# Later weight loads for the last experts, and in-place sums with moved waits in the last pairs

## The diff under test

The weight groups 5, 6 and 7 are issued by ScalarE at pairs 4, 8 and 13 instead of 3, 5 and 8; pair 13 is the fourth routed one. So that pair 13 and what follows can have code of their own, the loop over the routed pairs starts at pair 16 instead of 14. GpSimd signals the last group as ready inside pair 15 instead of before its first row additions. In the last pairs the sum is written in place over the loaded sums (late_y) instead of into yt, and VectorE no longer waits for earlier additions from yt (s_lst). The combination of the two sums of the last pair (sums_of_last) now comes after hT of the last pair. The waits for the last joins and additions are on SyncE instead of GpSimd.

```diff
--- before.py
+++ after.py
@@ -1429,7 +1429,7 @@
             return 2 * self.par + i
 
 
-    L0, L1 = H0 + 4, H1 - 2
+    L0, L1 = H0 + 6, H1 - 2
 
     def pairs(eng, body):
 
@@ -1447,6 +1447,10 @@
     def rows_of(dram, t):
         return dram[bass.ds(t * P, P)]
 
+    def late_y(pair, i):
+
+        return sums[:, pair.h - H1, i] if pair.summed else yt[:, pair.slot(i)]
+
     def after(eng_wait, s, n):
 
         if not (isinstance(n, int) and n <= 0):
@@ -1459,7 +1463,9 @@
              (2, "b"): (46, 49), (2, "c"): (49, 52), (3, "a"): (52, 53), (3, "b"): (53, 56), (3, "c"): (56, 58),
              (4, "a"): (58, 61), (4, "b"): (61, 64), (4, "c"): (64, 72)}
 
-    WEIGHTS_AT = {0: 2, 1: 3, 2: 4, 3: 5, 5: 6, 8: 7}
+
+    WEIGHTS_AT = {0: 2, 1: 3, 2: 4, 4: 5, 8: 6, H0 + 3: 7}
+    LAST_READY = H0 + 5
 
     def last_units(chain, pair, spot):
 
@@ -1541,7 +1547,13 @@
         pairs(sp, body)
         end = Pair(H2 - 1, (H2 - 1) // 2, (H2 - 1) % 2)
         wait(s_y, 2 * end.h + 1)
-        sp.dma_start(rows_of(SUM[0], end.t[0]), yt[:, end.slot(0)]).then_inc(s_last, 16)
+        sp.dma_start(rows_of(SUM[0], end.t[0]), late_y(end, 0)).then_inc(s_last, 16)
+
+        for n in range(2):
+            wait(s_join[n], 16)
+        wait(s_join[2], 16 * (EARLY // 2))
+        for r in range(4):
+            wait(s_lst[r], 16 * ((LATE // 2 - 1 + (r < 2) * ((LATE // 2 - 1) % 2)) // 2))
         sp.wait_ge(s_last, 32)
 
     def gpsimd(pool):
@@ -1581,7 +1593,7 @@
         chain = heads["gpsimd"](pool, between)
         chain(24, 72)
         pads()
-        for n in range(E // 2):
+        for n in range(E // 2 - 1):
             weights_ready(n)
 
         all_of("x2_stored", "cleared")
@@ -1602,6 +1614,8 @@
         def body(before, pair, following, later):
             if before.exists and before.kind == ROUTED:
                 add_rows(before)
+            if is_at(pair, LAST_READY):
+                weights_ready(E // 2 - 1)
 
         pairs(pool, body)
 
@@ -1625,7 +1639,7 @@
                 wait(s_join[pair.h - H1], 16)
             for i in range(2):
                 wait(s_y, 2 * pair.h + i + 1)
-                pool.dma_start(rows_of(SUM[0], pair.t[i]), yt[:, pair.slot(i)], accum_op=ALU.add).then_inc(s_lst[pair.slot(i)], 16)
+                pool.dma_start(rows_of(SUM[0], pair.t[i]), late_y(pair, i), accum_op=ALU.add).then_inc(s_lst[pair.slot(i)], 16)
 
         wait(s_yp, H1)
         load_sum(1, 2, 2, s_sl[2])
@@ -1641,12 +1655,6 @@
             if m == 2:
                 load_sum(0, LATE // 2 - 1, 0, s_sl0)
             add_late(Pair(H1 + m, (H1 + m) // 2, (H1 + m) % 2))
-        for n in range(2):
-            wait(s_join[n], 16)
-        wait(s_join[2], 16 * (EARLY // 2))
-        for r in range(4):
-            wait(s_lst[r], 16 * ((LATE // 2 - 1 + (r < 2) * ((LATE // 2 - 1) % 2)) // 2))
-
     def scalar(act):
         def x_out(pair):
             for i in range(2):
@@ -1715,7 +1723,7 @@
         end = Pair(H2 - 1, (H2 - 1) // 2, (H2 - 1) % 2)
         act.wait_ge(s_y, 2 * end.h + 2)
         act.sem_inc(s_acg, 1)
-        act.dma_start(rows_of(SUM[0], end.t[1]), yt[:, end.slot(1)]).then_inc(s_last, 16)
+        act.dma_start(rows_of(SUM[0], end.t[1]), late_y(end, 1)).then_inc(s_last, 16)
 
     def vector(dve):
         steps = [0]
@@ -1827,9 +1835,7 @@
             else:
                 dve.wait_ge(s_sl[n], 16)
             for i in range(2):
-
-                dve.wait_ge(s_lst[pair.slot(i)], 16 * (n // 2))
-                dve.tensor_tensor(yt[:, pair.slot(i)], ps_y[:, i], sums[:, n, i], ALU.add).then_inc(s_y, 1)
+                dve.tensor_tensor(late_y(pair, i), ps_y[:, i], sums[:, n, i], ALU.add).then_inc(s_y, 1)
 
         def body(before, pair, following, later):
             if before.exists:
@@ -1858,9 +1864,6 @@
                 tables()
             if before.exists and before.summed:
                 y_sum(before)
-            if is_at(pair, H2 - 1):
-                sums_of_last()
-
         chain = heads["vector"](dve)
         for name in ("parts", "relu"):
             for s, n in done[name]:
@@ -1869,6 +1872,7 @@
         pairs(dve, body)
         end = Pair(H2 - 1, (H2 - 1) // 2, (H2 - 1) % 2)
         hT_out(end)
+        sums_of_last()
         y_sum(end)
 
     def tensor(pe):
```

## The computation

```python
x = x + attention(layernorm(x))
h = layernorm(x).reshape(4096, 512)
scores = sigmoid(h @ router_w.T)
idx = top_k(scores + e_bias, 4)
w = scores[idx] / (sum(scores[idx]) + 1e-20)
for e in range(16):                       # routed experts, width 192
    g, u = split(h @ gate_up[e].T)
    routed += combine[:, e] * (silu(g) * u @ down[e].T)
shared = silu(h @ sg.T) * (h @ su.T) @ sd.T
return x + routed + shared
```

## The kernel as it stood

| what | value |
|---|---|
| time, median of 3 runs | 1960.85 us (1960.29 to 1961.43) |
| profiled execution's own time | 1964.42 us |
| span of the profiled execution | 1962.4 us |
| PE busy | 1878.1 us (96%) |
| DVE, ACT, POOL busy | 52%, 50%, 47% |
| granted TensorE clock, mean | 0.983 |
| chain that ended last | PE 83%, ACT 5%, DMA 4%, DVE 3% |
| a routed pair in the loop, by starts of the first ps_gu matmul (1234.94, 1244.28) | 9.34 us |
| ACT issues groups 2 to 7 at (two loads of 1024 KB each) | 1109.8, 1122.3, 1133.5, 1145.2, 1165.5, 1199.4 us |
| mean DMA share in 1400:1600 | 0.72 |
| the last stores from yt, issued (SyncE, ScalarE) and us to landing | 1948.9 and 1949.5, 6.2 and 6.6 |

### Profiler output for the unedited kernel

The page is one execution under the profiler, slowest core; times in us unless marked ns, Lnnn a source line. Parts: engine busy times, 40 slices in busy tenths (PEclk is TensorE's granted clock), DMA queues, the critical chain, the costliest instruction groups (busy, mean ns, idle before and its releaser), DMA issues.

```text
span 1962.4 us, 34945 instructions
## 1 busy us (share of the span) xinstructions
PE 1878.1 (96%) x9240; PEld 966.9 (49%) x9241; DVE 1024.2 (52%) x1989; ACT 981.8 (50%) x1919; POOL 925.8 (47%) x1131
## 2 busy tenths in 40 slices
PE   6799999999999999999999899999999999999995
PEld 5444445444544454454333454555555555555552
DVE  5667777878788778877887152222112211221111
ACT  3356776677667767776776532323332322232320
POOL 3533566676666766675543550333333333333342
PEclk9799999999999999999999999999999999999998
DMA  6423234534353435333442796677767776776679
GB/s 191 110 67 75 71 94 130 149 102 108 127 153 97 106 128 151 95 97 117 139 160 98 260 363 218 143 143 141 141 143 140 143 142 143 141 143 141 144 161 200
DMA packets 158486, 275.59 MB, mean 140 GB/s; under 512 B 28640, under 2 KB 64736, under 8 KB 155552
## 3 DMA queue, kind: packets, MB, share of 16 engines
q0 software_dynamic: 41392, 106.96, 26.2%
q1 hardware_dynamic: 108688, 147.61, 26.0%
q10 hardware_dynamic: 8288, 19.58, 2.9%
HBM read 143.55 MB, written 136.27 MB: 143 GB/s over the span
## 4 chain that ended last, share of the span: by engine, by line
PE 83%; ACT 5%; DMA 4%; DVE 3%; issue 2%; SPq 1%; POOL 1%; another core or an unknown queue 0%; DVEq 0%; POOLq 0%; ACTq 0%
PE ps_gu L1903 21%; PE ps_pv L1210 12%; PE ps_exp L1197 10%; PE ps_max L1183 9%; PE ps_y L1922 7%; PE ps_misc L1103 5%; PE ps_y L1926 4%; PE ps_x L1882 3%; ACT prob L723 3%; DVE mx L973 2%; PE ps_misc L1128 2%; PE ps_misc L1152 1%; DMA out<-yt 1%; PE ps_misc L1223 1%; PE ps_misc L1074 1%
## 5 line engine op out<-in xcount | busy, mean ns | idle before, releaser
L973 DVE TENSOR_REDUCE mx<-ps_max 128x2 f32<-128x1024 f32 x512 | 618.3, 1220 | 174.7 <-PE ps_max L1183 156.9
L723 ACT ACTIVATE prob<-ps_exp 128x512 f32<-128x512 f32 x1024 | 584.3, 597 | 155.5 <-PE ps_exp L1197 137.2
L1197 PE MATMUL ps_exp<-qs,ks 98*128 98x512 bf16 x1024 | 392.1, 384 | 24.9 <-ACT prob L723 19.9
L1903 PE MATMUL ps_gu<-wts_sb,xT 128*128 x1152 | 402.7, 493 | 0.5 <-issue 0.2
L1599 POOL DMA_INDIRECT out<-yt,idx x72 | 111.9, 1553 | 471.0 <-ACT yt L1672 464.4
L1183 PE MATMUL ps_max<-ks,qs 96*128 96x512 bf16 x1024 | 308.5, 383 | 9.9 <-DVE mx L973 5.1
L1776 DVE COPY hT<-ps_h 128x384 f32<-128x384 f32 x88 | 49.1, 558 | 469.9 <-PE ps_h L1912 397.3
L1903 PEld LDWEIGHTS ps_gu<-wts_sb,xT 128*128 128x128 f32 x1152 | 207.3, 190 | 169.9 <-issue 55.4
L1210 PE MATMUL ps_pv<-prob,vs 128*32 128x512 f32 x2048 | 252.6, 607 | 0.0
L1662 ACT ACTIVATE gs<-ps_gu 128x192 f32<-128x192 f32 x176 | 58.2, 330 | 370.9 <-PE ps_gu L1903 354.4
L1197 PEld LDWEIGHTS ps_exp<-qs,ks 98*128 98x128 bf16 x1024 | 99.6, 98 | 210.9 <-ACT prob L723 92.7
(11 more groups left out here) (191 smaller groups left out, 2150.9 us busy)
## 6 DMA issues: line engine op xcount, KB each, us to landing
xt<-rows_by_expert SPq DMA_DIRECT2D x144, 264.5 KB
dnr_sb<-in_dnr SPq DMA_DIRECT2D x144, 128.0 KB
qk_parts<-parts POOLq DMA_DIRECT2D x112, 120.0 KB, 3.5
qs<-qk_parts SPq DMA_DIRECT2D x64, 192.0 KB, 3.1
wts_sb<-in_wts ACTq DMA_DIRECT2D x12, 1024.0 KB, 8.7
x_sb<-in_x SPq DMA_DIRECT2D x16, 512.0 KB
qs<-qk_parts SPq DMA_DIRECT2D x64, 128.0 KB, 3.0
x_plus_memory<-am SPq DMA_DIRECT2D x16, 512.0 KB
```

Source lines behind the costliest of these rows:

```text
L723: act.activation(prob[:, s, q], ps_exp[:, q % 2], ACT.Exp, scale=SCALE).then_inc(s_exp, 1)
L973: dve.tensor_reduce(mx[:, k % 2, 4 * s + 2 * p:4 * s + 2 * p + 2], ps_max[:, p], AX_X, ALU.max).then_inc(s_maxd, 1)
L1197: pe.matmul(ps_exp[:, q % 2], ks[0:ROWS + MROWS, kk, s * P:(s + 1) * P], qs[0:ROWS + MROWS, kk, q], start=True, stop=True).then_inc(s_sc, 1)
L1903: mm = pe.matmul(ps_gu[:, i, 0:2 * I], xT[:, i, d], w, start=(d == 0), stop=(d == DC - 1))
```

## On the chip

Run time stayed within half a per cent, down by 0.49%.

| | before | changed |
|---|---|---|
| time, median of 6 runs | 1960.57 us (1957.23 to 1962.92) | 1950.9 us (1947.67 to 1954.17) |
| ratio of the times | | 0.9951, 95% interval 0.9941 to 0.9961 |
| span of the profiled execution | 1962.4 us | 1947.2 us |
| granted TensorE clock, mean | 0.983 | 0.987 |

The kernel became 9.7 us faster by the medians (7.6 to 11.6 us by the interval).

A forecast was written before the change was run, and what follows sets the result against it. The prediction took full DMA engines to bound the run-up and the last pairs, and TensorE the middle, at 9.34 us a pair. It summed 1960.85 - 5.0 (run-up) - 1.0 (tail) = 1954.9 us, range 1951.0 to 1960.0.

The forecast's parts named there:

- The run-up: About 1140 to 1205 us: 2.1 MB leave the DMA backlog, xt lands in time; 5.4 us go, 5.0 counted.
- the clock term: Four ps_y matmuls behind the load of xt: 3.39 us at low clock becomes 1.72, 1.7 us gained.
- The middle: Routed pairs, TensorE at 9.34 us a pair: last group loads among row additions, 0 us, at worst 1 or 2.
- the other side: Fourth routed pair: late 2.1 MB stalls TensorE about 8 us, tail gives nothing, 1963.9 us; chance of slower 0.07.
- The order of the last pairs: From 1900 us: last pair's sum some 7 us sooner, but full DMA engines still end near 1956 us.
- The tail as a whole: From 1900 us: 1.0 us gained for VectorE's dropped waits and the waits moved from GpSimd to SyncE together.

The follow-up runs named there:

- the weight part alone: Kernel before with only groups 5, 6, 7 issued at pairs 4, 8, 13, loop from pair 16 and last group signalled in pair 15: 1954.99 us, ratio 0.9970.
- the tail part alone: Changed kernel with groups 5, 6, 7 at pairs 3, 5, 8 again, loop from pair 14 and all groups signalled at once: 1958.48 us, ratio 0.9988.

## Looking back

### Why the prediction was too careful: the run-up held, the closing was missed

The main cause of the gain of 9.7 us is the weight schedule: 2.1 MB of expert weights no longer load in the full queues just ahead of the routed pairs, where TensorE waited for the load of xt. With the weight part alone the kernel takes 1954.99 us, 5.9 us less than before by the ratio (3.5 to 8.2). The second cause is that GpSimd no longer holds the final waits: with these put back on it the changed kernel takes 1953.40 us instead of 1950.9, a ratio of 0.9973 instead of 0.9951.

**The run-up: predicted -5.0 us; the cause was right, the size came out too small.** The prediction took the DMA engines as full around 1180 us (405 GB/s), and reckoned that 2.1 MB of expert weights taken out of the backlog would end 3.7 us of TensorE's idle time at the load of xt, and 1.7 us of slow clock behind it. The run-up, from the second tile's first ps_gu of pair 1 to the first routed ps_gu, fell from 93.44 us to 88.23 us in the changed kernel, and to between 86.16 and 87.70 us in the five others with groups 6 and 7 later. With the weights alone put back it was 93.70 us, with a stall of 5.4 us at that load and the granted clock at 0.50 behind it. The averages, 93.6 us with the groups early and 87.2 us with them later, differ by 6.4 us.

That the first two traces differ by 5.2 us, so near to 5.0, is partly luck: 1.3 us of it is a wait at ps_misc, which only the trace of before has, while TensorE's wait at the load shrank by 2.4 us and did not go. The load did not become 5.2 us shorter in them either (16.81 against 17.21 us), and the queues stayed full (383 GB/s at a share of 1.04). What all eight traces show is that it lands earlier. Counted from the start of the run-up, it landed at 79.0 and 78.5 us with the groups early; with them later it landed at 74.7 to 75.5 us in four traces, and in two TensorE did not wait for it at all. Where the stall shrank to 1.3 us the clock did not fall, and ps_y took 1.72 us. Group 5 has no measurable share: issued at pair 3 as before, it left the time at 1949.85 us.

The Trainium skill says in "TensorE: Matmul & The Clock Gate", Part 1, that the array's clock is gated by how busy TensorE has been. By that rule the clock term comes and goes with the stall, and the traces agree: four matmuls took 3.39 us at a granted clock of 0.62 behind 3.7 us of idle time, and 1.72 us at 1.00 behind 1.3 us.

**The middle: predicted 0 us, at worst 1 or 2, right in its bound.** In the six traces with the last group loaded in the fourth routed pair, the routed pairs take 720.06 to 721.87 us, 720.7 on average; in the two without, 719.93 and 719.81. That is a cost of about 0.8 us. It is no wait for a transfer: TensorE's only waits in these pairs are at issue, 0.4 to 1.4 us in total in the six and 0 and 0.2 us in the two. In the changed kernel it is one of 1.1 us near 1253 us, where the loop begins, so the later start of the loop is the likelier cause, which no run tested alone. The forecast of the other side, 8 us of stalls from the late group, did not occur.

**The order of the last pairs: predicted to be worth almost nothing, and not shown to be worth more.** The prediction said that VectorE and TensorE would end some 7 us sooner and that the full queues would eat it. They did end sooner: hT of the last pair was at 1926.98 us, 9.9 us behind the first ps_gu of that pair, where it had been 15.6 us behind (1942.38 against 1926.78). The transfers did not follow. From GpSimd's first load of late sums to the last wait for a landing it takes 57.4 to 57.6 us in the four kernels with the sums through yt, and 55.9, 56.4, 57.2 and 57.4 us in the four with sums in place, 0.8 us less on average. With the sums sent through yt again the changed kernel took 1950.38 us, no more than with them in place. The windows of the whole stretch, before and after, fit the prediction's reason:

```profile
1900.00:1957.00 57.00, 41.22 (x140) 20.75 (x139) 11.74 (x26) 6.98 (x16) 22.28 (x27) 0.88 0.99 221
```

```profile
1889.00:1945.00 56.00, 40.17 (x145) 20.97 (x143) 11.73 (x26) 8.08 (x18) 22.54 (x27) 0.89 1.00 230
```

The mean DMA share is 0.99 and 1.00, so an earlier issue finds hardly a gap to fill. The last plain stores, issued 7.9 us sooner against the last pair, took longer: SyncE's needed 9.8 us to land instead of 6.2. The Trainium skill says in "DMA: Bandwidth & Descriptors", section "Queues, rings and completion order", that each DMA engine takes packets from the queues in turn. The trace agrees in so far as the last plain stores land in 6.2 and 6.6 us while the last additions from GpSimd's own queue, issued some 8 us before them, need 15.6 and 15.4 us; but these also differ in kind, so it is no proof.

**The tail as a whole: predicted -1.0 us, the step that failed.** The prediction put the order and the moved waits together at 1.0 us and took the end of the transfers, near 1956 us, for the end of the kernel. The last landing was at 1957.2 us, and it never priced the 5.2 us from there to the end of the span, 1962.4 us. They hold GpSimd's closing drain, 4.65 us long, which starts only when GpSimd's last wait is over. With the waits on SyncE the drain begins while the transfers run, at 1927.6 us in the changed kernel. In all five traces of such kernels it ends 2.5 us behind the last landing, in the three with the waits on GpSimd 4.9 us behind it. From the last wait to the end of the span that is 2.3 us instead of 4.9 us, 2.6 us less. The tail, from the last pair's first ps_gu to the end of the span, shows it in both pairs of kernels that differ by the place of the waits alone. It falls from 34.04 to 31.31 us with the old order, and from 33.98 to 30.08 us with the new one, where 1.4 us are the last landing, which scatters. In the times it is 2.2 us with the old order (ratios 0.9970 and 0.9959, intervals that overlap) and 2.5 us by the medians with the new one (0.9973 and 0.9951, intervals that do not). With the tail part alone the kernel gains 2.4 us (0.4 to 4.3), more than the 1.0 predicted, though the interval holds 1.0 too, and less than the 5.5 us that the tails of the first two traces suggest. Of the 3.7 us between the forecast gain of 6.0 and the measured 9.7, about 0.9 us belong to the weights (5.9 instead of 5.0) and the rest to the tail.

**What stays open.** In the trace before, GpSimd's first load of late sums came 26.9 us ahead of the last pair's ps_gu, in the seven others 27.8 to 28.6 us. The weight part may have a share in that, as its trace has a tail 1.6 us shorter under the same tail code; with the tail part alone it was 27.8 us, so some of it is scatter. Whether the order of the last pairs is worth 0 or 1.7 us is below what these intervals can tell: the stretches of the traces say 0.8 us. By the times the changed kernel became 0.5 us faster when only the sums went through yt again, and 1.6 us slower (by the ratios) when the whole order was the old one. Group 6 was never moved alone. Group 7 was issued at 1199.4 us, behind the landing of the load at 1192.4, and group 5 made no difference, so group 6 is left as the cause of the stall. Why GpSimd's drain still needs 2.5 us behind the last landing when it began 17 us or more before its end is not shown either. The best estimate from the runs is 5.9 us for the weights, 2.2 to 2.7 us for the waits and about 1 us for the order, together 9.1 to 9.6 us of the measured 9.7. The two parts measured alone give 5.9 + 2.4 = 8.3 us, which their intervals allow too.

### What to carry to other kernels

Price the end of a kernel to the last line of the trace, not to the last landing: here 5.2 us lay behind it, and about 2.5 us of them went away when another engine waited for the last transfers and GpSimd could close while they ran. Where the DMA queues were full, faster compute bought at most 1.7 us here for additions that came 7.9 us sooner, while moving weight loads out of such a stretch took 5 to 7 us off it, and the stretch behind it became 0.8 us longer. Compare two traces by stretches between the same instructions, since ahead of the change they can differ by more than the change is worth.

### What the runs showed of the hardware

- GpSimd's DRAIN at the end took 4647 ns in all three traces where it came after the last landing, to the nanosecond, and ended 2.1 us behind SyncE's last wait in all five where it began beside the transfers, lasting 17.5 to 21.2 us. SyncE's took 7 ns and ScalarE's 152 or 153 ns.
- Up to the second tile's first ps_gu of pair 1, where no edit acts, the eight traces differ by 6.5 us (1106.87 to 1113.41 us). The 6 runs of the kernel before span 5.7 us. A single pair of spans could not have told 9.7 us from 15.
- The size of the stall at the load of xt scatters: with the same weight code it was 0.8 to 1.3 us in four traces and absent in a fifth, and 3.7 and 5.4 us in the two with the weights early.
